# GLA input statistics in groups with only the roots on GpSimd, a reordered opening, the bias split by rows, and the first h of the feed-forward stage rescaled earlier

## What was changed

In the GLA stage the mean and variance of x go into buffers for all tiles. VectorE adds EPS and negates the mean for a group of tiles (tiles 0-1, 2-3, 4-7), and GpSimd does one power and one product for each group instead of three instructions for each tile. For the output VectorE adds EPS and negates the mean, GpSimd does the power, and ScalarE multiplies the shift. The slots -2 to 0 of VectorE are written out as `opening()`, with the statistics of tiles 0 and 1 first and the first two weight pieces later; the other engines' orders follow, and the numbers of idle products are set anew. The bias split becomes two passes on VectorE and two roundings on ScalarE, where each of the three rows ends up with its own part; the last pass stands behind the slots. The weight turn of group 8 moves ahead of the last output, and the load of x's tiles 2 to 7 moves ahead of some weight loads. In the feed-forward stages slot 0 is written out, h of tile 0 is rescaled after the first step of slot 1, from slot 4 on (first of the two stages) the rescale stands ahead of the down sum, and 11 idle products in slot 1 go.

```diff
     tail = INNER - (HK - 1) * P
     HALF = INNER // 2
     idle_before_x = {0: 6}
-    idle_before_h = {1: 11} if attention else {1: 11, tiles: 3}
+    idle_before_h = {} if attention else {tiles: 3}
     x = mem["x"]
     with ExitStack() as ctx:
         done = front.done
...
                 V.tensor_copy(proj.rows_of(c, n), proj.rows_bank(c, n)).then_inc(done["p_rows_v"], 1)
 
             def slot(t, p):
+                rescale_first = proj and t >= MATMUL_LAG
                 if proj and t == 2:
                     dve.wait_ge(attention["cleared"], 1)
+                if t == 0:
+                    front.statistics(dve, t + 4)
+                    gated(t, p)
+                    for n in range(STAGES):
+                        H.stage(dve, n, t)
+                        if n == 1:
+                            X.rescale(dve, t + 2)
+                    for n in range(STAGES):
+                        X.stage(dve, n, t + 3)
+                    return
                 if there(t):
                     gated(t, p)
                 if in_parts(t):
@@ -427,18 +438,20 @@
                         H.stage(dve, n, t)
...
                         X.stage(dve, n, t + 3)
-                    if n == 1 and there(t - 2):
+                    if n == 0 and t == 1 or n == 2 and rescale_first and there(t - 1):
+                        H.rescale(dve, t - 1)
+                    if n == (2 if rescale_first else 1) and there(t - 2):
                         add_down(t - 2)
                         if proj:
                             project_stats(t - 2)
+                    if n == 2 and t >= 2 and not rescale_first and there(t - 1) and not in_parts(t) and not in_parts(t - 1):
+                        H.rescale(dve, t - 1)
                     if n == 2 and ahead(t + 4):
                         front.statistics(dve, t + 4)
                     if proj and n == 1 and there(t - ROPE_LAG):
                         project_cosines(t - ROPE_LAG)
                     if proj and n == 5 and there(t - PARTS_LAG):
                         project_rest(t - PARTS_LAG)
-                    if n == 2 and there(t - 1) and not in_parts(t) and not in_parts(t - 1):
-                        H.rescale(dve, t - 1)
                     if n == 3 and ahead(t + 2):
                         X.rescale(dve, t + 2)
                     if proj and n == 4 and there(t - TURN_LAG):
...
 
 DEEP = 3
 
-IDLE_MATMULS = {(-1, "x"): 14, (0, "v"): 4, (0, "level 2"): 3, (0, "x"): 3, (0, "level 4"): 3,
-                (1, "level 2"): 6, (1, "level 64"): 7, (1, "level 4"): 3, (2, "level 2"): 5, (2, "level 64"): 9,
+
+STATISTICS_TILES = {0: (4, 5), 1: (6, 7)}
+STATISTICS_GROUPS = ((0, 2), (2, 4), (4, CHUNKS))
+
+IDLE_MATMULS = {(-1, "x"): 2, (0, "v"): 3, (0, "level 2"): 4, (0, "x"): 3, (0, "level 4"): 14, (0, "level 8"): 8,
+                (1, "level 2"): 6, (1, "level 64"): 7, (1, "level 4"): 3, (2, "level 16"): 6, (2, "level 2"): 5, (2, "level 64"): 9,
                 (CHUNKS - 2, "level 8"): 9, (CHUNKS - 1, "level 8"): 5, (CHUNKS, "output"): 5,
-                (CHUNKS + 1, "output"): 12, (CHUNKS + 1, "out"): 3}
+                (CHUNKS + 1, "output"): 5, (CHUNKS + 1, "out"): 3}
 
 
...
 WEIGHT_PIECES = -(-WEIGHT_COLS // WEIGHT_PIECE)
 
 TURN_GROUPS = {FIRST_TURN_SLOT: ([], [0, 1]), FIRST_TURN_SLOT + 1: ([2, 3], [4, 5]),
-               FIRST_TURN_SLOT + 2: ([6, 7], [8])}
+               FIRST_TURN_SLOT + 2: ([6, 7, 8], [])}
 
 
 def weight_groups(held):
...
+        q_scratch = q_start[0:3].rearrange("p a k n -> p (a k n)")
+        bias_rest, bias_rounded = q_scratch[:, 0:3 * D], q_scratch[:, 3 * D:5 * D].bitcast(BF16)[:, 0:3 * D]
+        past_first = f[0:3, 0, 0:1]
 
         WB = WEIGHT_COLS // FP4_BLOCK
         ffn_rows, spare = lent[:, 0:WEIGHT_COLS], lent[:, WEIGHT_COLS:]
...
-                if j >= DEEP:
-                    dve.wait_ge(done["xn"], j - DEEP + 1)
-                V.bn_aggr(mv[:, p, :], stats[:, p, :]).then_inc(done["moments"], 1)
+                V.bn_aggr(mv[:, j, :], stats[:, p, :]).then_inc(done["moments"], 1)
+
+            def group_moments(n):
+
+                first, end = STATISTICS_GROUPS[n]
+                dve.wait_ge(done["moments"], end)
+                V.tensor_scalar(shift[:, first:end], mv[:, first:end, 0], -1.0, None, ALU.mult)
+                V.tensor_scalar(rstd[:, first:end], mv[:, first:end, 1], EPS, None,
+                                ALU.add).then_inc(done["var_eps"], 1)
 
             def query(j, p):
 
...
-            def split_bias():
+                dve.wait_ge(done["omoments"], j + 1)
+                V.tensor_scalar(oshift[:, p, :], omv[:, p, 0:1], -1.0, None, ALU.mult)
+                V.tensor_scalar(orstd[:, p, :], omv[:, p, 1:2], EPS, None, ALU.add).then_inc(done["ovar_eps"], 1)
+
+            def split_bias(part):
 
                 rows, to = loads["bias"], attention["w"]["bias"]
-                dve.wait_ge(*loads["att"])
-                V.tensor_copy(bias_part[0], rows[:]).then_inc(done["bias0"], 1)
-                dve.wait_ge(done["bias0"], 1)
-                V.tensor_tensor(bias_left[0], rows[:], bias_part[0],
-                                ALU.subtract).then_inc(done["bias_left0"], 1)
-                V.tensor_scalar(bias_sum, bias_part[0], ident[0:3, 0:1], None,
-                                ALU.mult).then_inc(done["bias_sum0"], 1)
-                dve.wait_ge(done["bias_left0"], 1)
-                V.tensor_copy(bias_part[1], bias_left[0]).then_inc(done["bias1"], 1)
-                dve.wait_ge(done["bias1"], 1)
-                V.tensor_tensor(bias_left[1], bias_left[0], bias_part[1],
-                                ALU.subtract).then_inc(done["bias_left1"], 1)
-                dve.wait_ge(done["bias_sum0"], 1)
-                V.scalar_tensor_tensor(bias_sum, bias_part[1], ident[0:3, 1:2], bias_sum, ALU.mult,
-                                       ALU.add).then_inc(done["bias_sum1"], 1)
-                dve.wait_ge(done["bias_left1"], 1)
-                dve.wait_ge(done["bias_sum1"], 1)
-                V.scalar_tensor_tensor(to[:], bias_left[1], ident[0:3, 2:3], bias_sum, ALU.mult, ALU.add)
+                if part == 0:
+                    dve.wait_ge(*loads["att"])
+                    V.tensor_tensor(past_first, ident[0:3, 1:2], ident[0:3, 2:3], ALU.add).then_inc(done["past_first"], 1)
+                    dve.wait_ge(done["past_first"], 1)
+                    dve.wait_ge(done["bias_rounded"], 1)
+                    V.scalar_tensor_tensor(bias_rest, bias_rounded, past_first, rows[:], ALU.mult,
+                                           ALU.subtract).then_inc(done["bias_rest"], 1)
+                else:
+                    dve.wait_ge(done["bias_rounded"], 2)
+                    V.scalar_tensor_tensor(to[:], bias_rounded, ident[0:3, 2:3], bias_rest, ALU.mult, ALU.subtract)
 
             def weights_largest(n):
 
...
                     take_level(t - 1, p_late, 4)
-                if there(t + 2):
-                    statistics(t + 2, (p + 2) % DEEP)
+                for j in STATISTICS_TILES.get(t, ()):
+                    statistics(j, j % DEEP)
+                if t == 1:
...
-                    split_bias()
+                    split_bias(0)
                 if nxt:
                     query_starts(t + 1, p_next)
                     query_level(t + 1, p_next, 0)
 
+            def opening():
+
+                statistics(0, 0)
+                statistics(1, 1)
+                group_moments(0)
+                query(0, 0)
+                running_sums(0, 0)
+                decays(0, 0)
+                for n in range(3):
+                    deltas(0, 0, n)
+                query_starts(0, 0)
+                query_level(0, 0, 0)
+                statistics(2, 2)
+                statistics(3, 0)
+                group_moments(1)
+                take_diagonal(0, 0)
+                query(1, 1)
+                running_sums(1, 1)
+                query_level(0, 0, 1)
+                take_level(0, 0, 0)
+                decays(1, 1)
+                for n in range(len(WEIGHT_STAGES)):
+                    weights(-1, n)
+                for j in STATISTICS_TILES[0]:
+                    statistics(j, j % DEEP)
+                query_level(0, 0, 2)
+                take_level(0, 0, 1)
+                for n in range(3):
+                    deltas(1, 1, n)
+                for n in range(len(WEIGHT_STAGES)):
+                    weights(0, n)
+                query_level(0, 0, 3)
+                take_level(0, 0, 2)
+                query_starts(1, 1)
+                query_level(1, 1, 0)
...
-            in_slots(slot, -2, tiles + 2, DEEP)
+            opening()
+            for t in range(1, tiles + 2):
+                slot(t, t % DEEP)
+            split_bias(1)
             dve.wait_ge(loads["masks"], 2 * 16)
             for n, name in enumerate(("mask_q", "mask_k")):
...
-            def minus_root(j, p, name, spread, out, shift, moments):
-
```

(104 more changed lines are left out.)

4 lines of the change are left out of this document (removed).

## The computation

```python
x = x + gla(layernorm(x))        # gated linear attention, two heads of 128
x = x + ffn(layernorm(x))        # fp4 block-quantised gate/up/down, 256 -> 704 -> 256
x = x + attention(layernorm(x))  # 16 heads of 16, rope, causal softmax, with biases
x = x + ffn(layernorm(x))

def _layernorm(x, axis=-1, eps=1e-05):
    m = jnp.mean(x, axis=axis, keepdims=True)
    v = jnp.var(x, axis=axis, keepdims=True)
    return (x - m) / jnp.sqrt(v + eps)

# in gla: q = silu(x@wq), k = sigmoid(x@wk), v = x@wv, f = 1-k, g = log f,
# theta = cumsum(sign(f-0.5))*pi, q and k turned by cos/sin theta, scan
# S = S*exp(g) + k v ; o = q S ; then:
        gate = jax.nn.sigmoid(x @ wg1 @ wg2)
        out = out * gate
        out = (out - mu) * jax.lax.rsqrt(var + EPS) * norm_w
        return out @ wo
```

## Baseline

| what | value |
|---|---|
| median of 3 runs | 527.6 us (527.48 to 528.5) |
| the profiled execution's own time | 528.6 us |
| its span, slowest core (core 7) | 526.8 us (cores 523.2 to 526.8) |
| PE, DVE, ACT, POOL busy | 91%, 77%, 49%, 50% of the span |
| chain that ended last | PE 58%, DVE 25%, issue 7%, ACT 6%, POOL 4% |
| GLA stage | about 0 to 163 us |
| first feed-forward stage begins | 163.4 us (first matmul that turns x) |
| granted TensorE clock | 0.997 of full over the core |

### One profiled run, no edit

The page is one execution under the profiler, slowest core; times in us unless marked ns, Lnnn a source line. Parts: engine busy times, 40 slices in busy tenths (PEclk is TensorE's granted clock), DMA queues, the critical chain, the costliest instruction groups (busy, mean ns, idle before and its releaser), DMA issues.

```text
span 526.8 us, 9421 instructions; the slowest of 8 cores (523.2 to 526.8 us)
## 1 busy us (share of the span) xinstructions
PE 478.4 (91%) x3286; PEld 324.7 (62%) x3286; DVE 407.8 (77%) x873; ACT 260.6 (49%) x596; POOL 265.8 (50%) x354
## 2 busy tenths in 40 slices
PE   3988888889998999998899799999999987999996
PEld 2877777778885766654666555444444325676664
DVE  0899998888675999875468989996768632799965
ACT  2545466665444313235567455666577783423221
POOL 3489999999734787757553004000000120587651
PEclk9999999999999999999899999999999999999999
DMA  7930000000003000000000000000000000000000
GB/s 196 295 84 2 1 1 1 3 0 2 1 1 80 2 0 1 0 0 2 1 0 2 1 3 2 2 2 1 1 2 2 2 1 1 0 12 10 21 10 31
DMA packets 8128, 10.31 MB, mean 20 GB/s; under 512 B 969, under 2 KB 7634, under 8 KB 8018
## 3 DMA queue, kind: packets, MB, share of 16 engines
q1 hardware_dynamic: 8082, 9.71, 6.9%
HBM read 8.60 MB, written 1.05 MB: 18 GB/s over the span
## 4 chain that ended last, share of the span: by engine, by line
PE 58%; DVE 25%; issue 7%; ACT 6%; POOL 4%; DMA 0%; DVEq 0%; ACTq 0%; POOLq 0%
PE ffn_shared_ps L794 7%; PE att_OT_ps L2408 6%; PE ffn_gate_ps L675 6%; PE att_ST L2391 6%; PE ffn_up_ps L675 5%; PE att_MX L1990 5%; DVE att_maxes L2231 3%; PE gla_z_ps L1783 2%; DVE gla_queries L1142 2%; PE ffn_gate_ps L693 2%; PE ffn_p_misc L703 1%; PE ffn_up_ps L703 1%; PE ffn_hT_ps L760 1%; PE gla_score_ps L1725 1%; DVE gla_att L1160 1%
## 5 line engine op out<-in xcount | busy, mean ns | idle before, releaser
L2345 ACT ACTIVATE att_PT<-att_ST 128x512 f32<-128x512 f32 (+3 forms) x192 | 83.1, 493 | 31.7 <-PE att_ST L2394 23.1
L2231 DVE TENSOR_REDUCE att_maxes<-att_MX 128x1 f32<-128x512 f32 (+3 forms) x141 | 83.5, 655 | 15.2 <-PE att_MX L1993 9.2
L206 POOL TENSOR_SCALAR front_rstd<-front_mv 128x1 f32<-128x1 f32 x16 | 7.2, 448 | 127.8 <-DVE front_mv L200 127.4
L2391 PE MATMUL att_ST<-att_QT,att_KT 128*128 128x512 bf16 (+3 forms) x192 | 60.7, 328 | 2.7 <-ACT att_PT L2345 2.1
L1990 PE MATMUL att_MX<-att_KT,att_QT 128*128 128x512 bf16 (+3 forms) x176 | 53.4, 331 | 1.0 <-DVE att_maxes L2231 0.6
L794 PE MATMUL ffn_shared_ps<-wdT,ffn_hqT 128*128 128x256 f32 x192 | 48.5, 394 | 1.4 <-ACT ffn_hqT L632 0.9
L1382 POOL TENSOR_TENSOR gla_keys<-gla_keys,gla_prod 128x256 f32<-128x256 f32 x55 | 42.3, 774 | 3.7 <-PE gla_score_ps L1726 2.6
L794 PEld LDWEIGHTS ffn_shared_ps<-wdT,ffn_hqT 128*128 128x128 f32 x192 | 33.8, 189 | 15.3 <-issue 6.4
L675 PE MATMUL ffn_up_ps<-wuT,ffn_xqT 128*128 128x352 f32 x128 | 43.1, 459 | 0.0
L675 PE MATMUL ffn_gate_ps<-wgT,ffn_xqT 128*128 128x352 f32 x128 | 41.7, 469 | 1.1 <-ACT ffn_xqT L638 1.1
L2408 PE MATMUL att_OT_ps<-att_PT,att_V 128*32 128x512 f32 (+3 forms) x384 | 41.0, 498 | 0.4 <-ACT att_PT L2345 0.4
(11 more groups left out here) (279 smaller groups left out, 1220.7 us busy)
## 6 DMA issues: line engine op xcount, KB each, us to landing
att_KT<-const_fills SPq DMA_DIRECT2D x1, 1024.0 KB, 12.4
att_QT<-const_fills SPq DMA_DIRECT2D x1, 1024.0 KB, 7.8
out<-x_all SPq DMA_DIRECT2D x8, 128.0 KB, 1.7
x_all<-x SPq DMA_DIRECT2D x1, 768.0 KB, 9.5
att_QT<-L_ffn_w_down SPq DMA_DIRECT2D x1, 704.0 KB, 11.7
att_QT<-L_ffn_w_gate SPq DMA_DIRECT2D x1, 640.0 KB, 7.3
att_QT<-L_ffn_w_up SPq DMA_DIRECT2D x1, 640.0 KB, 9.0
gla_mask<-const_level_masks SPq DMA_DIRECT2D x1, 448.0 KB, 11.0
```

What stands on the lines that cost most here:

```text
L2231: VE.tensor_reduce(unit_maxima(maxes, u), unit_part(MX[:, u % UNIT_RING, :], u), AX.X, ALU.max).then_inc(done["unit_max"], 1)
L2345: A(PT[:, m % 2, hh, cs:QHALF], ST[:, (GROUP * m + hh) % SCORE_RING, cs:QHALF], ACT.Exp, scale=SCALE_B).then_inc(done["exp"], 1)
L2391: last = mm(ST[:, n % SCORE_RING, cs:QHALF], KT[:, h, kt * P:(kt + 1) * P], QT[:, qh, h, cs:QHALF], start=True, stop=not diag)
```

## A guess before measuring

GpSimd, coupled with VectorE, was taken to set the GLA slot, and VectorE's own work to limit it afterwards. 527.6 - 8 - 4.5 - 1.5 = 513.6, put at 514.5 us for some lost slot gain, range 508 to 521.

## Measured

Run time went up by 0.52%.

The changed kernel takes 530.8 us (median of 19 runs) against 528.0 us before: slower by 0.52%, ratio 1.0052 with a 95% interval of 1.0039 to 1.0066. Neither the direction nor the size of the forecast held. The profiled execution of the changed kernel was a disturbed one (537.4 us; cores 0 and 1 of the first die ran long at a lower clock), so its lines are read from core 2, which has a span of 525.2 us, while times are medians of all runs and ratios leave disturbed runs out, which in one experiment leaves a single run.

The account below looks back on a forecast made before the run.

Parts of the forecast that it names:

- The feed-forward stages: Both feed-forward stages: first h about 3 us earlier, 11 idle products gone, VectorE holding the chain; 1.5 us less together.
- The moved rescale: Rescale of h in the feed-forward stages: given no size of its own within the 1.5 us less for both.
- The idle products: Feed-forward stages: 11 idle products go, a part of them, 1.34 us, on the chain; within the 1.5 us less.
- TensorE's clock: GLA opening: TensorE at its lower clock, named only as part of the slower case of 529 us.
- The GLA slots: GLA slots: VectorE's 1.36 us idling goes, plus about 0.3; four at 1.6, slot 1 0.8, two late 0.8; 8 us less.
- The opening: Start of the GLA stage: only reorders VectorE's work, which is dense after 14 us; put at zero.
- The bias split: End of the GLA stage: one pass of about 1 us stays, last output gated near 151; 5 less about 0.5 us.
- The strongest way to the other side: VectorE limits the slots, the opening costs what the bias split gives, TensorE's clock lower; 529 us; slower by over 0.2%: 0.05.

## Looking back

### Why the prediction was wrong

The main cause of the measured outcome is the feed-forward part of the change. Alone on the kernel before it took 532.2 us against 527.7 (4.6 us slower, ratio 1.0087), while the changed kernel without it took 526.3 us (0.26% faster than before). The two together, -0.26% and +0.87%, come to +0.61%, near the 0.52% that was measured. In size the forecast missed by more in the GLA part (12.5 us less forecast, 1.3 us measured) than in the feed-forward part (1.5 us less forecast, 4.6 us more measured); the sign comes from the feed-forward part. The mean span of the eight cores, over the runs that the ratios use, says the same: 524.5 us before, 523.3 with the GLA changes alone, 528.5 with the feed-forward changes alone, 527.0 with both.

Inside the feed-forward part, starting from the GLA changes alone at 0.9974 of before: with the moved rescales added 1.0006, with slot 0 written out too 1.0069, with the idle products out too 1.0052, which is the changed kernel. So the moved rescales are 0.32%, and the written-out slot 0 is 0.63% with the idle products in, and 0.31% with them out (1.0021 with slot 0 alone put back in the changed kernel). The idle products themselves stay within the intervals.

- **The feed-forward stages (forecast: 1.5 us less in both together).** This is the step that failed and turned the sign. It had the first h about 3 us earlier, and took VectorE's work in slot 0 as the same work in another order. The rescale of the first h came 11.60 us after that h and not 10.68, so 0.9 us later. But VectorE's short operations on x now stand beside GpSimd's two passes over h: two of 16 numbers per partition took 1.43 us and not 0.17, each ending with GpSimd's instruction, and h of tile 1 came 9.55 us and not 6.29 us after h of tile 0, in both stages. Of that, 1.5 us came back in the next slot. With slot 0 put back in its old order the kernel took 528.9 us and not 530.8, and 528.2 and not 531.7 where the idle products were in. The Trainium skill (SBUF — State Buffer, Who interferes with whom) says that VectorE and GpSimd share a pair of ports, that a `tensor_scalar` can take it and that the one which comes second waits to the end of the other's instruction, while on this chip a `tensor_reduce` never contends. The trace agrees as far as it goes: the two `tensor_scalar` end with GpSimd's instructions, and the reduction just ahead of the first, whose last 0.2 us run beside the same GpSimd add, took 0.41 us, as it does before.
- **The moved rescale.** It was counted as part of the gain. With slot 0 in the old order and the idle products in place it took 528.2 us, 0.32% over the kernel with none of the feed-forward changes: VectorE, which takes its work in order, waits 1.24 us for GpSimd's rounding where it had other work to do before. The rescale of the first h came 1.0 us sooner (9.67 us after it and not 10.67), and h of tile 2 0.84 us later. Where the clock held, that cost 0.4 us in both stages together. The rest goes with a wait of TensorE of 2.68 us near 245 us, which only the kernels with the moved rescales have (before: 1.51, 1.02 and 1.03 us instead): on the five cores whose clock fell right behind it, the work from the first h to the end took 354.3 to 355.6 us, on the other three 352.9.
- **The idle products.** Their removal was booked as a small gain. With the GLA changes and these taken out the time was 0.9975 of before, and with the GLA changes and these in, 0.9974: no difference within the intervals of 0.15%, though the clock did fall on four cores in the second stage. Putting them back in the changed kernel gave nothing either (531.7 us).
- **TensorE's clock** was named as a danger in the opening only. It fell in both feed-forward stages: on six of eight cores near 180 us, behind a wait of 1.9 us and mostly before the next one of 0.6 us was over, on six near 248 us, behind the wait of 2.68 us, and on all eight near 462 us. The Trainium skill (TensorE: Matmul & The Clock Gate, What's actually happening) says that the clock has two levels and that how busy the array has been sets which one is granted. The trace agrees so far: the falls are to 0.50, and they follow the waits. About half of the 4.6 us of the feed-forward changes (2.4 us) is lost by the order where the clock falls at most briefly: with these changes alone, two cores needed 354.9 us from the first h to the last sum, against 352.5 before. The other six cores of the same execution, with more or longer falls, needed 356.8 to 358.4 us. So the falls are the other half on the cores that end last; no run holds the clock up to show it apart from the order.
- **The GLA slots (forecast: 8 us less).** The mechanism was right and mis-sized. GpSimd's relief was there (19.2 to 17.0 busy us of 20) and VectorE's wait of 1.36 us shrank to 0.32, but a slot lost 0.7 us and not 1.6 (16.26 to 15.54): VectorE's idle time fell by 1.05 us where 1.36 was forecast, and its busy time, forecast 0.3 us lower, rose from 14.73 to 15.06 us. Its instructions still take as long as what GpSimd does beside them allows: one product of a weight piece went from 2.08 to 1.50 us in such a slot and takes 0.82 us in a late one, while others grew, as a product for the queries from 0.42 to 0.87 us. VectorE was then the full engine with 19.45 of 20. Five slots gave 3.5 us. The forecast's own terms, four slots at 1.6, one at 0.8 and two late ones at 0.8, make 8.0 us only if the two late slots share their 0.8.
- **The opening (forecast: zero).** It cost 1.9 us at the start of tile 7's diagonal, counted against the same statistics in the old opening (129.2 and 127.3 us; 129.2 before), and so took back all that the relief of GpSimd had won. Which part of it costs was not run apart; the trace shows this: the first diagonal comes 2.5 us sooner, but two weight pieces then stand as blocks on VectorE ahead of the levels of tile 0, and GpSimd idles 4.55 us until the next scores are there (timeline of GpSimd, core 2 after):

```profile
25.11 0.20 POOL L1423 TENSOR_TENSOR gla_prod<-gla_prod 128x8 f32<-128x8 f32 x1
29.86 0.81 POOL L1440 TENSOR_TENSOR gla_keys<-gla_keys,gla_prod 128x256 f32<-128x256 f32 x1 [4.55 <-PE gla_score_ps L1808]
```

Before, the steps of a weight piece stood one by one between those of the levels. So slots 0 and 1 took 34.0 us together and not 27.9. Seven of eight cores also show a fall of the clock between 35 and 45 us, but it is not what costs: slot 0 took 17.60 us on the eighth too, where it took 12.53 before.

- **The bias split (forecast: 4.5 us less).** Right in kind, 2.3 us in size on every core in the trace of the kernel with this change alone (525.7 us, ratio 0.9961, interval 0.9919 to 1.0002). VectorE was free at 151.1 us as forecast, but the last output's sums on TensorE end at 153.5 us before and 153.8 us after: VectorE waited for them 2.65 us. The pass that stays took 1.52 us and not about 1. The forecast took the end of the removed work as the new start, without looking up when the other input of the next instruction is ready.
- **The strongest way to the other side** that the prediction named (529 us, through the opening and fewer idle products) came near the time, and named the wrong place: the opening took back the slots' gain, but what made the kernel slower than before was the feed-forward stage.

### What to carry to other kernels

Where VectorE and GpSimd work at the same time, an order is also a choice of what runs beside what: look up in the trace which long instruction of GpSimd will stand beside the short ones of VectorE before moving them, since a step of 0.17 us became 1.43 us. When work is taken off the path, the gain ends at the next input that is late; read that input's own time from the trace before the difference is booked. And background work that is spread over waits should not be gathered into blocks ahead of a chain that other engines follow: two openings with the same statistics differed by 1.9 us here. Last, look at the whole stage that an edit reaches: with the moved rescales TensorE has one wait of 2.68 us near the stage's end, where three shorter ones stood.

### What the runs showed of the hardware that was not expected

- A very short operation of VectorE can take as long as what is left of GpSimd's: `TENSOR_SCALAR` of 128 x 16 took 0.17 us alone and 1.43 us twice in a row, and both ended within 0.03 us of GpSimd's instruction. A `RECIPROCAL` of the same size between the two took 0.25 us beside GpSimd, and 0.20 before.
- Behind a wait of TensorE of 1.9 us, and on some cores part of the next of 0.6 us, its clock fell to half on six of eight cores, and on the other two it did not, in the same execution. Behind one pause of 2.21 us, where the idle products were left out alone, it fell on one core in the first feed-forward stage and on four in the second; behind one of 2.68 us on 18 of 40 cores in five kernels.
- The cores differ in more than they show in the medians: near 248 us the clock fell on six of eight cores of the changed kernel (1.5 us each, 2.9 on one), and in the kernel before it fell on one core near 258 us and on another near 297, which cost these 2.0 and 1.0 us. A kernel that waits for its slowest core pays for such falls: the slowest core of the changed kernel had a clock of at most 0.99 in every execution.
